# One drain of GpSimd in the middle of the mixture's last normalisation

## The chip, the cores and the metric

The program runs on one core of a Trainium2 chip. The metric is device time in microseconds (us) of one execution, from start to end on that core. The profile is of one further execution and counts from the first to the last recorded instruction. In it PE is the matrix engine (TensorE) and PEld its weight load, DVE is VectorE, ACT is ScalarE, POOL is GpSimd and SP is SyncE, which here only issues transfers. [...]

## The reference, cut to what matters

64 images of 96x96x3 are cut into 36 patches of 16x16x3 each, so there are 64 x 36 = 2304 tokens, each embedded into 192 numbers. Four blocks follow, each closed by "add the residual, then layer norm": causal attention with 12 heads, a pre-norm attention and MLP block, a second attention with a distance bias, and a mixture of experts. The change lies in the end of the last one:

```python
probs = softmax(x @ router_w);  gates, idx = top_k(probs, 2);  gates /= gates.sum()
routed = sum over the two chosen experts e of gate_e * (silu(x @ w_gate[e]) * (x @ w_up[e])) @ w_down[e]
shared = (silu(x @ ws_gate) * (x @ ws_up)) @ ws_down
alpha  = sigmoid(x @ sg_w + sg_b)
h = layernorm(h + alpha * shared + (1 - alpha) * routed)      # (v - mean) / sqrt(var + 1e-5)
```

The last line's layer norm is computed per token; its result is the output.

## The kernel before, in words

The program is a sequence of blocks of straight code: the embedding, the first attention, the second attention with the MLP, the third attention, and the mixture (`moe_stage`, the `with` of L1731). In each block every engine has its own list of instructions, and semaphores that are waited for and counted up order the lists against each other. At the end of a block every engine does a drain and meets the others at a barrier, in which POOL waits until the four others have arrived and then releases them. The instructions of this block end carry the line of the `with` that opened the block: L2434 (embedding), L371 (first attention), L2801 (second attention with the MLP), L2827 (third attention) and L1731 (mixture). After the second attention with the MLP, and again at the end of the program, `release` (L194 and L195) has POOL clear the semaphores that are no longer needed, with a short drain ahead of each clearing, and puts one more barrier behind it.

In the mixture the 2304 tokens are worked on in six groups of 384, that is of three tiles of 128. POOL has no arithmetic on the way of the experts: it scatters the tokens with indirect transfers, 18 for each of the two chosen experts (L1867), and then scatters the 43 tiles of expert results back into token order (L1872). SP reads these results back (L1813). POOL then adds the two rows of each token (`add_pair`, L1879), and DVE adds that to the accumulator, takes mean and variance, and writes variance plus 1e-5.

The end of the layer norm is cut between three engines. For the first five groups POOL computes the power -0.5 for three tiles in one instruction and a shift from it (`out_pow`, L1830 and L1833), ACT applies both (`normalise`, L2116), and SP stores the group (L1818). The order on POOL is written out by hand: the groups are numbered 0 to 5, `ahead` is 4, and the fifth group is number 4. Its residual needs the shared expert's second product from the matrix engine (L1952), which comes late, so POOL meets a wait ahead of `out_pow(4)`. The sixth group is done tile by tile: DVE takes the statistics of a tile (`finish_last`), POOL the power of it (`last_pow`, L1839), DVE applies mean and power (`normalise_last`, L2319), and SP stores the tile (L1822). SP waits for the landing of all stores before it goes to the block's end. POOL has no instruction behind the third `last_pow` but the block's end.

The order on POOL around the change:

```python
            for i in range(1, ahead):
                add_pair(i)
                out_pow(i - 1)
            out_pow(ahead - 1)
            out_pow(ahead)
            for t in range(3):
                last_pow(t)
```

Of the kernel before, what the change touches and what calls it, by code (L numbers as in the profile page):

```python
# [1713 lines left out]
def moe_stage(nc, kept, psum, ident, neg_half, name, rings, h_rows, rows_2, dst, w_gu, w_router, sg_bias, w_dn_shared,  # L1714
# [16 lines left out]
    with Sems(nc, name, kept) as S, ExitStack() as ctx:  # L1731
# [63 lines left out]
        @block.sync  # L1795
        def _(sp):
            for s in range(2):
                sp.wait_ge(S[f"rows_scattered{s}"], 16 * NT)
            sp.wait_ge(S["combined"], 3 * (ahead - 1))
            for j in range(SLOT_TILES):  # L1800
                if j == x_near:
                    sp.wait_ge(S["combined"], 3 * ahead)
                if j >= x_ring:
                    placed(sp, j - x_ring)
                sp.dma_start(x_in[j % x_ring][:, :], sorted_rows[j * P:(j + 1) * P, :]
                             ).then_inc(S[f"x_loaded{j % x_ring}"], 16)
            sp.wait_ge(S["residual_kept"], 2)
            sp.wait_ge(S["combined"], 3 * ahead)
            all_placed(sp)
            for i in late_order:  # L1810
                now = slice(3 * i, 3 * i + 3)
                for s, rows_ in enumerate((h_rows, rows_2)):
                    sp.dma_start(rows_[:, now, 0:D],  # L1813
                                 results[s * TOK + i * MW:s * TOK + (i + 1) * MW, :].rearrange("(t p) n -> p t n", p=P)
                                 ).then_inc(S[f"results_loaded{i}"], 16)
            for i in range(iters - 1):
                sp.wait_ge(S["y_ready"], 3 * i + 3)
                sp.dma_start(dst(i), acc[:, 3 * i:3 * i + 3, :]).then_inc(S["y_stored"], 16)  # L1818
            for t in range(3):
                n = 3 * (iters - 1) + t  # L1820
                sp.wait_ge(S["last_y_ready"], t + 1)
                sp.dma_start(dst(iters - 1)[:, t, :], acc[:, n, :]).then_inc(S["y_stored"], 16)  # L1822
            sp.wait_ge(S["y_stored"], 16 * (iters + 2))

        @block.gpsimd
        def _(pool):
            def out_pow(i):
                now = slice(3 * i, 3 * i + 3)
                pool.wait_ge(S["var_ready"], 2 * i + 2)
                nc.gpsimd.tensor_tensor(rstd[:, now], var_eps[:, now], neg_half[:, :], ALU.pow  # L1830
                                        ).then_inc(S["rstd_ready"], 1)
                pool.wait_ge(S["rstd_ready"], i + 1)
                nc.gpsimd.tensor_tensor(shift[:, now], minus_mean[:, now], rstd[:, now], ALU.mult  # L1833
                                        ).then_inc(S["shift_ready"], 1)

            def last_pow(t):
                n = 3 * (iters - 1) + t
                pool.wait_ge(S["last_var_ready"], t + 1)
                nc.gpsimd.tensor_tensor(rstd[:, n:n + 1], var_eps[:, n:n + 1], neg_half[:, 0:1], ALU.pow  # L1839
                                        ).then_inc(S["last_rstd_ready"], 1)  # L1840

            nc.gpsimd.memset(ones[:, :], 1.0).then_inc(S["ones_ready"], 1)
            nc.gpsimd.memset(upto_e[:, :, :], 1.0).then_inc(S["ones_ready"], 1)
            nc.gpsimd.iota(iota128[:, :], pattern=[[P, NT]], base=0, channel_multiplier=0,
                           allow_small_or_imprecise_dtypes=True)
            nc.gpsimd.iota(iota_tiles[:, :], pattern=[[1, SLOT_TILES]], base=0, channel_multiplier=0,
                           allow_small_or_imprecise_dtypes=True)
            pool.wait_ge(S["ones_ready"], 2)
            nc.gpsimd.affine_select(out=before_p[:, :], in_=ones[:, :], compare_op=ALU.is_gt, fill=0.0,
                                    base=0, pattern=[[1, P]], channel_multiplier=-1)  # L1850
            nc.gpsimd.affine_select(out=upto_e[:, :, :], in_=upto_e[:, :, :], compare_op=ALU.is_ge, fill=0.0,
                                    base=0, pattern=[[1, EXPERTS], [-1, EXPERTS]], channel_multiplier=0
                                    ).then_inc(S["constants_ready"], 1)
            for s, rows_ in enumerate((h_rows, rows_2)):
                nc.gpsimd.iota(rows_[:, :, D:D + 1].bitcast(U32), pattern=[[P, NT], [0, 1]], base=s * TOK,
                               channel_multiplier=1).then_inc(S["ids_placed"], 1)
                nc.gpsimd.memset(rows_[:, :, D + 2:ROW], 0.0).then_inc(S["ids_placed"], 1)
            for p in range(2):
                nc.gpsimd.memset(hid_b[p][:, :], 0.0).then_inc(S["hid_b_cleared"], 1)
            pool.wait_ge(S["ids_placed"], 4)  # L1860
            pool.wait_ge(pads_written, 32)
            pool.wait_ge(S["rows_copied"], iters)
            pool.wait_ge(S["weights_placed"], 2)
            for s, rows_ in enumerate((h_rows, rows_2)):
                pool.wait_ge(S["slot_ready"], s + 1)
                for t in range(NT):
                    nc.gpsimd.indirect_dma_start(  # L1867
                        out=sorted_rows, out_offset=bass.IndirectOffsetOnAxis(ap=slot[:, s, t:t + 1], axis=0),
                        in_=rows_[:, t, :], in_offset=None).then_inc(S[f"rows_scattered{s}"], 16)
            for j in range(SLOT_TILES):  # L1870
                pool.wait_ge(S["out_ready"], j + 1)
                nc.gpsimd.indirect_dma_start(  # L1872
                    out=results,
                    out_offset=bass.IndirectOffsetOnAxis(ap=x_in[j % x_ring][:, D:D + 1].bitcast(U32), axis=0),
                    in_=out[j % out_ring], in_offset=None).then_inc(S[f"result_placed{j % signals}"], 16)
            def add_pair(i):
                now = slice(3 * i, 3 * i + 3)
                pool.wait_ge(S[f"results_loaded{i}"], 32)
                nc.gpsimd.tensor_tensor(rows_2[:, now, 0:D], rows_2[:, now, 0:D], h_rows[:, now, 0:D], ALU.add  # L1879
                                        ).then_inc(S["results_added"], 1)  # L1880

            add_pair(0)
            add_pair(ahead)
            add_pair(ahead + 1)
            for i in range(1, ahead):
                add_pair(i)
                out_pow(i - 1)
            out_pow(ahead - 1)
            out_pow(ahead)
            for t in range(3):  # L1890
                last_pow(t)
# [1031 lines left out]
```

## Time and profile before

| | |
|---|---|
| time, median of three executions | 950.01 us (946.84 to 950.54) |
| span of the profiled execution, first to last instruction | 943.4 us |
| median less span: what lies around the span | 6.6 us |
| PE busy in the span | 835.2 us (89%) |
| DVE busy | 543.5 us (58%) |
| ACT busy | 459.1 us (49%) |
| POOL busy, by 471 instructions | 406.1 us (43%) |

The profile gives the span of its execution and no time of that execution beside it; the 6.6 us are the difference to the median of the three. Sequencer instructions, and so drains and barriers, are not in the busy times, so the table alone cannot show what a drain costs. They are seen in the answer that lists every instruction of one source line, and as waits of the other engines' queues. Each engine's slice of the timeline lists its working instructions in order of time with the idle time ahead of each.

### The profile page before, as it was taken

The page shows a single profiled execution, that of the slowest core. Times are in us where ns is not written, and L with a number is a line of the kernel's source. Part 1 is how long each engine was busy: PE and PEld are TensorE (multiplying, and loading weights), DVE is VectorE, ACT ScalarE, POOL GpSimd, SP SyncE. Part 2 cuts the span into 40 slices and gives each one's busy share as a digit, 9 for nine tenths or more (in the row PEclk, how much of TensorE's full clock was granted, in tenths as well). Part 3 has the DMA queues.
Part 4 walks back from the last instruction along what each step waited for, and adds up shares of the span by engine and source line. Part 5 has one row for each costly group of instructions (what it writes and reads, how often), then busy time and mean ns, then how long its engine had stood idle before and what let it go on. Part 6 is the DMA issues. An engine that isn't in the chain of part 4 may idle for free. (4 is left out here: it accounts for less than half of the span.)

```text
span 943.4 us, 20900 instructions
## 1 busy us (share of the span) xinstructions
PE 835.2 (89%) x7535; PEld 751.7 (80%) x7535; DVE 543.5 (58%) x1467; ACT 459.1 (49%) x1148; POOL 406.1 (43%) x471
## 2 busy tenths in 40 slices
PE   6999999999997999979999889988799159999985
PEld 5989998899985777768999867777589159899885
DVE  2145565455665888873834258988774012666563
ACT  1146555555552778843455357777361001455441
POOL 3434454334554434442422267778504720244451
PEclk9999999999999999987999979999899659999998
DMA  9710101111010321217000026332001211233161
GB/s 302 246 48 21 30 26 35 39 30 30 25 35 15 52 41 28 29 16 181 1 1 1 1 61 136 66 67 42 5 2 43 77 34 29 76 98 101 61 190 41
DMA packets 103492, 55.76 MB, mean 59 GB/s; under 512 B 67200, under 2 KB 94192, under 8 KB 103392
## 3 DMA queue, kind: packets, MB, share of 16 engines
q1 hardware_dynamic: 98384, 43.63, 19.0%
q0 software_dynamic: 3792, 7.84, 2.4%
q10 hardware_dynamic: 1216, 2.95, 1.0%
q8 instruction: 63, 1.03, 0.5%
q14 instruction: 37, 0.30, 0.1%
HBM read 29.81 MB, written 13.97 MB: 46 GB/s over the span
## 5 line engine op out<-in xcount | busy, mean ns | idle before, releaser
L931 POOL TENSOR_TENSOR attn_prob<-attn_prob,attn_recip 100x432 f32<-100x432 f32 x64 | 58.6, 915 | 75.1 <-DVE attn_recip L1310 74.8
L1872 POOL DMA_INDIRECT results<-moe_hid_shared x43 | 41.4, 962 | 92.0 <-ACT moe_hid_shared L2089 92.0
L450 POOL TENSOR_TENSOR attn_prob_x<-attn_prob,attn_recip 100x864 f32<-100x864 f32 x32 | 52.7, 1646 | 52.6 <-DVE attn_recip L759 52.6
L2064 ACT ACTIVATE moe_silu<-psum 128x384 f32<-128x384 f32 x36 | 17.6, 488 | 86.2 <-remote 45.4
L1596 ACT ACTIVATE mlp_hid<-psum,columns 128x384 f32<-128x384 f32 x72 | 38.1, 579 | 41.4 <-PE psum L96 41.4
L2244 DVE TENSOR_TENSOR moe_hid_shared<-psum,moe_silu 128x384 f32<-128x384 f32 x36 | 19.9, 554 | 59.8 <-remote 36.5
L1060 PEld LDWEIGHTS psum<-attn_prob_t,attn_values 108*64 108x64 f32 x1024 | 39.2, 142 | 12.3 <-ACT attn_prob_t L1179 7.8
L2479 PE MATMUL psum<-embed_w_tok,embed_patches 128*128 128x192 f32 x216 | 38.5, 338 | 10.0 <-DMA embed_w_tok<-in_tok_w 6.0
L1060 PE MATMUL psum<-attn_prob_t,attn_values 108*64 108x36 f32 x1024 | 41.5, 228 | 5.5 <-ACT attn_prob_t L1179 3.0
L1033 PE MATMUL psum<-attn_keys_a,attn_q_a 128*64 128x288 f32 x256 | 45.7, 436 | 0.0
L2479 PEld LDWEIGHTS psum<-embed_w_tok,embed_patches 128*128 128x128 f32 x216 | 36.5, 197 | 11.5 <-DMA embed_w_tok<-in_tok_w 6.0
L1172 ACT ACTIVATE attn_prob<-attn_prob 100x432 f32<-100x432 f32 x64 | 36.5, 571 | 16.6 <-POOL attn_prob L938 15.8
L1043 PE MATMUL psum<-ident,attn_prob 100*108 100x100 f32 x256 | 35.5, 263 | 9.7 <-POOL attn_prob L931 9.7
L103 PE MATMUL psum<-ring_a_hi,w_gu_a_hi 128*128 128x384 f32 x36 | 14.9, 415 | 32.3 <-issue 23.0
L1305 DVE TENSOR_REDUCE attn_row_sum<-attn_prob 100x12 f32<-100x432 f32 x64 | 38.1, 595 | 7.9 <-ACT attn_prob L1172 7.7
L1549 PE MATMUL psum<-mlp_w_dn_s,mlp_hid 128*128 128x192 f32 (+2 forms) x306 | 42.6, 290 | 0.0
L1549 PEld LDWEIGHTS psum<-mlp_w_dn_s,mlp_hid 128*128 128x128 f32 x306 | 42.0, 191 | 0.0
L436 POOL TENSOR_TENSOR attn_rstd<-attn_var_eps,neg_half 128x1 f32<-128x1 f32 x18 | 10.2, 568 | 71.4 <-DVE attn_var_eps L771 71.4
L686 ACT ACTIVATE attn_z_t<-psum 128x432 f32<-128x432 f32 (+2 forms) x32 | 16.2, 507 | 50.6 <-PE psum L566 50.5
L576 PE MATMUL psum<-w_o,attn_z_t 128*128 128x192 f32 x216 | 38.7, 329 | 0.9 <-ACT attn_z_t L686 0.6
L938 POOL TENSOR_TENSOR attn_prob<-attn_prob,attn_row_max 100x432 f32<-100x432 f32 x32 | 29.2, 912 | 24.0 <-DVE attn_row_max L1294 24.0
L553 PE MATMUL psum<-ident,attn_prob_x 100*72 100x100 f32 x384 | 38.4, 249 | 0.0
(470 smaller groups left out, 2834.0 us busy)
## 6 DMA issues: line engine op xcount, KB each, us to landing
embed_patches<-in_x SPq DMA_DIRECT2D x8, 768.0 KB, 23.2
sorted_rows<-mlp_pad_zeros SPq DMA_DIRECT2D x1, 4214.0 KB, 16.8
moe_hid_shared<-sorted_rows SPq DMA_DIRECT2D x43, 98.0 KB
attn_v<-attn_v_tok SPq DMA_DIRECT2D x16, 216.0 KB
attn_values<-attn_v_tok SPq DMA_DIRECT2D x96, 27.0 KB
side_raw_a<-in_w_gu_dram SPq DMA_DIRECT2D x8, 288.0 KB, 3.3
side_raw_b<-in_w_gu_dram SPq DMA_DIRECT2D x16, 144.0 KB, 3.4
h_rows<-results SPq DMA_DIRECT2D x6, 288.0 KB, 5.3
```

The source lines that it names most:

```text
L450: nc.gpsimd.tensor_tensor(prob_x[k % 2][:, :, :, :], prob[k % 3][:, :, :].rearrange("p h (a n) -> p h a n", a=1) .to_broadcast([QP, HEADS, ...
L553: last = nc.tensor.transpose(bank(3 + p)[0:UNIT, n * P:n * P + QP], prob_x[k % 2][:, 4 * p + n, :, :].rearrange("p a n -> p (a n)"), ident ...
L576: last = nc.tensor.matmul(out_ps, z_t[:, c, at:at + P], w_o[:, c, :], start=(c == 0), stop=(c == chunks - 1))
L931: nc.gpsimd.tensor_tensor(pr, pr, recip[k % 2][:, :].rearrange("p (h a) -> p h a", a=1) .to_broadcast([QP, HEADS, SEQ]), ALU.mult).then_in ...
L1033: last = nc.tensor.matmul(ps[64 * a:64 * a + 64, h0:h1, :], q[g % 2][:, at:at + 64], keys[g % 2][:, :, at:at + SEQ], start=True, stop=True)
L1060: last = nc.tensor.matmul(ps[r:r + 64, n // 2, a * SEQ:(a + 1) * SEQ], v[:, n, :], prob_t[k % 2][:, n, a, :], start=True, stop=True)
L1172: nc.scalar.activation(prob[k % 3][:, :, :], prob[k % 3][:, :, :], ACT.Exp).then_inc(S["exp_done"], 1)
L1305: nc.vector.tensor_reduce(row_sum[:, :], prob[k % 3][:, :, :], axis=AX.X, op=ALU.add).then_inc(S["sum_ready"], 1)
L1549: last = nc.tensor.matmul(bank(3 + t)[:, 0:w.shape[1]], hid_step(n)[:, t * MT:(t + 1) * MT], w, start=(n == 0), stop=(n == 17), skip_group ...
L1596: nc.scalar.activation(hid_step(n), bank(n % 3)[:, 0:MW], ACT.Gelu, bias=b_up[:, c:c + 1]).then_inc(S["gelu_done"], 1)
L1872: nc.gpsimd.indirect_dma_start(out=results, out_offset=bass.IndirectOffsetOnAxis(ap=x_in[j % x_ring][:, D:D + 1].bitcast(U32), axis=0), in ...
L2479: last = nc.tensor.matmul(out_bank(t), patches[:, t, c, :], w_tok[:, c, :], start=(c == 0), stop=(c == chunks - 1))
```

## The change

One instruction is added to POOL's list: a drain between `out_pow(3)` and `out_pow(4)`. [...] The added one carries no semaphore.

```diff
             for i in range(1, ahead):
                 add_pair(i)
                 out_pow(i - 1)
             out_pow(ahead - 1)
+            pool.drain()
             out_pow(ahead)
             for t in range(3):
                 last_pow(t)
```

Nothing is removed; the drain at the block's end stays.

## Rows read from the trace of the kernel before

**Rows 1.** Waits of SP's queue, 905 to 943: total us, times, longest.

```profile
SPq L1731 <- PEq L1731: 4.5, 1, 4.5
SPq L1731 <- DMA y<-moe_acc: 1.3, 1, 1.3
```

**Rows 2.** All of L1731: duration ns min/median/max, first and last start us.

```profile
L1731 POOLq EVENT_SEMAPHORE  x2: 17/17/17, 941.0 to 941.1; - x2
L1731 PEldq DRAIN  x1: 3115/3115/3115, 929.3 to 929.3; - x1
...
L1731 POOLq DRAIN  x1: 7118/7118/7118, 933.9 to 933.9; - x1
...
L1731 SPq COMPARE_BRANCH  x1: 33/33/33, 936.5 to 936.5; - x1
L1731 SPq DRAIN  x1: 7/7/7, 936.6 to 936.6; - x1
L1731 SPq EVENT_SEMAPHORE  x1: 17/17/17, 941.1 to 941.1; - x1
```

**Rows 3.** Last piece of the chain of waits: start us, us, what.

```profile
934.48 0.38 DVE moe_acc L2319
```

**Rows 4.** POOL's timeline: start us, us, instruction, idle before and releaser.

```profile
918.19 0.85 POOL L1830 TENSOR_TENSOR moe_rstd<-moe_var_eps,neg_half 128x3 f32<-128x3 f32 x1 [1.46 <-DVE moe_slot_f L2308]
919.12 0.20 POOL L1833 TENSOR_TENSOR moe_slot_f<-moe_slot_f,moe_rstd 128x3 f32<-128x3 f32 x1
928.50 0.85 POOL L1830 TENSOR_TENSOR moe_rstd<-moe_var_eps,neg_half 128x3 f32<-128x3 f32 x1 [9.18 <-DVE moe_slot_f L2308]
...
929.84 0.55 POOL L1839 TENSOR_TENSOR moe_rstd<-moe_var_eps,neg_half 128x1 f32<-128x1 f32 x1 [0.22 <-DVE moe_var_eps L2299]
...
933.90 0.54 POOL L1839 TENSOR_TENSOR moe_rstd<-moe_var_eps,neg_half 128x1 f32<-128x1 f32 x1 [1.40 <-DVE moe_var_eps L2299]
```

**Rows 5.** All of L2827, an earlier block's end.

```profile
L2827 POOLq DRAIN  x1: 657/657/657, 682.4 to 682.4; - x1
L2827 DVEq DRAIN  x1: 415/415/415, 683.0 to 683.0; - x1
L2827 SPq EVENT_SEMAPHORE  x1: 17/17/17, 683.6 to 683.6; - x1
```

**Rows 6.** POOL's timeline around that block's end.

```profile
682.39 0.55 POOL L925 TENSOR_TENSOR attn_rstd<-attn_var_eps,neg_half 128x1 f32<-128x1 f32 x1 [3.27 <-DVE attn_var_eps L1323]
683.64 0.21 POOL L1842 MEMSET moe_ones<- 128x128 f32 x1 [0.70 <-POOLq L2827]
```

**Rows 7.** All of L371, the first attention's end.

```profile
L371 POOLq DRAIN  x1: 652/652/652, 294.2 to 294.2; - x1
```

**Rows 8.** All of L194, the clearing of semaphores.

```profile
L194 POOLq DRAIN  x11: 58/83/163, 540.5 to 942.9; - x11
```

**Rows 9.** POOL's groups of instructions: busy us, mean ns, idle before.

```profile
L1872 POOL DMA_INDIRECT results<-moe_hid_shared x43 | 41.4, 962 | 92.0 <-ACT moe_hid_shared L2089 92.0
...
L1867 POOL DMA_INDIRECT sorted_rows<-h_rows,moe_slot x18 | 17.6, 977 | 37.4 <-DVE moe_slot L2213 32.2 <-issue 5.2
L1867 POOL DMA_INDIRECT sorted_rows<-rows,moe_slot x18 | 17.3, 963 | 5.5 <-issue 5.5
```

**Rows 10.** Busy us by stretch, then granted clock, DMA share, GB/s.

```profile
919.30:928.50 9.20, 9.20 (x58) 9.20 (x57) 3.24 (x13) 1.80 (x4) 0.02 (x2) 1.00 0.17 59
928.50:934.90 6.40, 3.84 (x24) 3.54 (x22) 4.09 (x15) 1.42 (x3) 2.69 (x5) 0.96 0.24 79
```

**Rows 11.** The same view around two earlier block ends.

```profile
41.30:43.60 2.30, 2.30 (x16) 2.30 (x15) 0.65 (x2) 0.00 (x0) 2.25 (x2) 1.00 0.00 0
...
682.30:683.00 0.70, 0.04 (x1) 0.00 (x0) 0.04 (x2) 0.00 (x0) 0.55 (x1) 1.00 0.00 0
```

**Rows 12.** Timeline of all engines: DVE at the sixth group.

```profile
930.43 0.42 DVE L2253 SCALAR_TENSOR_TENSOR moe_acc<-psum,moe_plus,moe_acc 128x192 f32<-128x192 f32 x1 [0.67 <-PE psum L1952]
930.76 0.37 DVE L2319 TENSOR_SCALAR moe_acc<-moe_acc,moe_picked,moe_rstd 128x192 f32<-128x192 f32 x1
```

**Rows 13.** POOL's timeline behind the last indirect transfers.

```profile
895.59 0.96 POOL L1872 DMA_INDIRECT results<-moe_hid_shared  x1 [0.82 <-ACT moe_hid_shared L2089]
901.84 1.43 POOL L1879 TENSOR_TENSOR rows<-rows,h_rows 128x576 f32<-128x576 f32 x1 [5.29 <-DMA rows<-results]
```

## The prediction

> **What bounds the kernel now.** I read the chain of waits first, and its end is the surprise: the last piece is DVE's third normalisation, over at 934.48 + 0.38 = 934.86 us [rows 3], while the span runs to 943.4. The chain does not name the last 8.5 us, because only sequencers work in them. So I went to the waits of SP's queue [rows 1] and to all instructions of L1731, the mixture's block end [rows 2]. SP issues the last store behind that normalisation, waits 1.3 us for its landing, and does its own drain at 936.6. Then it waits 4.5 us, the longest thing left in the program. The view puts that wait down to PE's sequencer; but PE's drain was over at 929.3 + 3.1 = 932.4, so it was another. It was POOL: its block-end drain starts at 933.9, lasts 7.118 us and ends at 941.0, and POOL's two barrier instructions (941.0 and 941.1) and SP's release (941.1) follow at once. From 936.6 to 941.0 nothing but this drain holds the end. What comes after it, to 943.4, is the clearing of semaphores and a second barrier.
>
> The second thing to see is why that drain is long. POOL's last power runs from 933.90 for 0.54 us [rows 4], so the drain covers that instruction and then another 941.02 - 934.44 = 6.58 us in which POOL shows no work. The third attention's block end has the same two steps: a power of 0.55 us at 682.39 and a drain of 657 ns over it [rows 5, 6], so about 0.1 us beyond the power. The first attention's end is alike, 652 ns [rows 7]. The eleven drains of L194 last 58 to 163 ns, and those of them that belong to the end of the program follow the long drain [rows 8]. What lies between the cheap drain at 682.4 and the long one at 933.9, and before none of the earlier cheap ones, are the 79 indirect transfers that POOL issues: 18 + 18 + 43 [rows 9]. I read the 6.5 us as a debt that these leave on POOL, which only a drain collects: 6.5 / 79 = 83 ns each, an estimate from rows 2, 4 and 9. POOL's additions and powers after the last indirect transfer did not pay it: the first, at 901.84, took 1.43 us [rows 13]. Nor did idle time: POOL stands still for 9.18 us ahead of the fifth group's power [rows 4], and the debt is there afterwards.
>
> **The change part by part.** One drain is added, nothing is moved or removed.
>
> The added drain. It is reached when the shift of the fourth group is done, 919.12 + 0.20 = 919.32. Behind it on POOL stands the fifth group's power, which before started at 928.50, released by DVE. The trace has no drain in this place, so its length is bounded: from below 0.04 to 0.16 us, as a drain with nothing to collect [rows 8], from above 7.12 us, the whole row of the long one, or 6.54 to 6.58 without the power inside it [rows 2, 4]. I take 6.55, since the same 79 transfers precede it and no drain lies between. It then ends at 919.32 + 6.55 = 925.87, and 2.6 us of the 9.18 us wait are left. Both ends of the bound are covered, so its cost is nothing; what hides it is the matrix engine's work on the shared expert, busy for all 9.20 us of that stretch, while POOL does 0.02 us [rows 10]. If the drain outlasted the 9.18 us, POOL's next idle time (0.22 us ahead of the first single-tile power [rows 4]) and DVE's reserve would take up a little: that power ends at 930.39 and DVE uses it at 930.76 [rows 4, 12], 0.37 us. From 9.18 + 0.22 + 0.37 = 9.8 us on, each further us would reach the last store.
>
> The block-end drain. It stays, and its new length is the one number that decides. Bounds: 0.1 us beyond the last power, as in rows 5 and 6, and 6.5 us beyond it, as now. I take the near end, because no indirect transfer lies between the two drains; only five instructions of the power and shift do, of the kind that precede the cheap drains. The drain then ends at 934.44 + 0.1 = 934.5.
>
> What is late next is SP: it arrives at 936.6 and does not move, because its path (power, normalisation, store, landing) holds no drain. SP is released about 0.15 us after the last engine arrives: at 682.4 DVE's drain ends at 683.0 + 0.415 = 683.4 and SP goes on at 683.6 [rows 5]. So 4.5 - 0.15 = 4.35 us of SP's wait go, and 0.15 stay; of POOL's 6.5 us the other 2.2 were under the last store anyway. The near end of the bound thus gives -4.35 us and the far end 0; a loss through the block-end drain is excluded, since it cannot collect more than now.
>
> The sum: span 943.4 - 4.35 = 939.05 us. Around the span lie 6.6 us to the median of 950.01, which I leave as they are: 945.7 us, or -0.46%.
>
> [...]
>
> **The rivals.**
>
> *The price belongs to each drain and is not a debt: no change, 950.0 us.* Then the added drain costs its 6.5 us in the wait, unseen, and the block-end drain costs them again. For it: there is only one long drain, so no row shows a second one with arithmetic between them. A mechanism for it lies in the traffic. At two early block ends, the embedding's at 41.3 and the third attention's, the transfer engines moved 0 GB/s [rows 11], while at the long drain SP's last stores were on their way (79 GB/s up to 934.9 [rows 10]), and POOL might wait for anybody's transfers. Against it: the last store has landed by 936.5 [rows 2], and the drain runs 4.5 us longer with no transfer there; and the L194 drains that follow are short.
>
> A second mechanism with the same result: the 6.5 us are a load of the drain's own code, and the five instructions between the drains displace it, so that it is paid twice; not displaced, it would give the 945.7 of the forecast. Of the chance below it has 0.02. No row shows a load, and a change of kind is not dear elsewhere: the first addition after the indirect transfers and the first instruction after a drain took 1.43 and 0.21 us [rows 13, 6]. [...]
>
> *The drain lasts longer in the middle than at the end: slower.* At 933.9 the other engines have all but stopped. At 919.3 the matrix engine runs without a gap, DVE and ACT work for 3.24 and 1.80 us, and transfers move 59 GB/s [rows 10]; if the collecting needs memory that these occupy, and is due in full at each drain, it could take double the 7.1 us, 14.2. That is 14.2 - 9.8 = 4.4 us beyond the point from which it decides, and with the block end as dear as now the time is 950.0 + 4.4 = 954.4, more if it more than doubles. Against it: POOL's power takes the same 0.85 us at 918.19 and at 928.50 beside these engines [rows 4], and the indirect transfers a mean of 962 to 977 ns in all three groups [rows 9]. If it doubled but was a debt, SP would be 4.4 us late and the saving of 4.35 would be used up: 950.1.
>
> *The change does nothing*, since the added drain collects less than the block end's (only part of the debt is due yet). All 79 transfers were issued by 896.6 [rows 13], 22.7 us before, and the addition at 901.84 works on their results [rows 13], so I see no part that could be late. The time would lie between 945.7 and 950.0.
>
> **How the numbers follow.** The forecast has 0.84; no change and the partial debt together 0.11; the longer drain 0.05. About 0.5%, 4.75 us, is what a measurement of this kernel can tell from no change, and my 4.35 us lie just inside it. The three executions shown differ by 3.7 us among themselves, so a median can fall 1 to 2 us to either side. Given the forecast, a little under half of that lies beyond 4.75 us: 0.45 x 0.84 = 0.38 for faster. The rest of the forecast (0.46), the no-change cases (0.11) and a fifth of the third rival (0.01) make 0.58 for the same, and 0.04 stay for slower. The range goes from 945.7 less 2.9 for the scatter of a median, 942.8, up to the no-change cases, 950.2.
>
> **What would show it.** In the changed kernel's trace a POOL drain of about 6.5 us stands at 919.3 and ends by 926; the fifth group's power still starts when DVE releases it; the block-end drain of L1731 lasts 0.65 us or so; SP's wait at L1731 falls from 4.5 to 0.2 us; the span is 939.0. I am wrong if the block-end drain is still near 7 us (the price is per drain), if the added drain is short (it collects nothing there), or if the fifth group's power waits for POOL itself instead of DVE.

## The result, and the profile after

The kernel with the drain takes 942.18 us (median of 22 executions, 935.13 to 947.09); the kernel before, run beside it, 946.29 us (22 executions, 939.69 to 951.55). The medians lie 4.1 us apart, 0.43%. The ratio over these executions is 0.9949, with a 95% interval of 0.9931 to 0.9967: a gain of 0.51%, or 4.8 us. The forecast was a gain of 4.35 us, 0.46%, and in us 945.7 with a range of 942.8 to 950.2. The gain was there; the time itself lies 0.6 us below the range.

The changed kernel's profiled execution has a span of 941.1 us and took 942.83 us. SP's waits (us in total, times, longest) and the mixture's block end show the step that the forecast hung on; they answer to [rows 1, 2]:

```profile
SPq L1731 <- DMA y<-moe_acc: 1.3, 1, 1.3
SPq L1731 <- PEq L1731: 0.2, 1, 0.2
```

```profile
L1731 POOLq DRAIN  x1: 641/641/641, 935.9 to 935.9; - x1
...
L1731 SPq DRAIN  x1: 7/7/7, 938.7 to 938.7; - x1
L1731 SPq EVENT_SEMAPHORE  x1: 17/17/17, 938.9 to 938.9; - x1
```

A q behind a name stands in these rows at drains, at the barrier's semaphores and at branches; the profile's page calls PEq PE's sequencer. The profile counts none of them as busy: in the kernel before, PE, PEld, DVE, ACT and POOL are busy for 0.00 us each from 934.9 to 943.4 us, and until 941.0 POOL's drain runs there.

SP's wait at the barrier falls from 4.5 to 0.2 us, and the block-end drain from 7118 to 641 ns. The 6.5 us have moved to the added drain (L1889). Below it POOL's timeline (start us, us, instruction, idle before), as in [rows 4]:

```profile
L1889 POOLq DRAIN  x1: 6773/6773/6773, 921.1 to 921.1; - x1
```

```profile
921.18 0.20 POOL L1833 TENSOR_TENSOR moe_slot_f<-moe_slot_f,moe_rstd 128x3 f32<-128x3 f32 x1
930.56 0.85 POOL L1830 TENSOR_TENSOR moe_rstd<-moe_var_eps,neg_half 128x3 f32<-128x3 f32 x1 [9.19 <-DVE moe_slot_f L2309]
```

The drain ends at 921.14 + 6.77 = 927.91, 6.54 us behind the shift; the fifth group's power is still released by DVE, 2.6 us later, after a wait of 9.19 us where it was 9.18. The last piece of the chain, as in [rows 3], is the same normalisation:

```profile
936.54 0.38 DVE moe_acc L2320
```

From its end to the end of the span it is 941.1 - 936.92 = 4.2 us, where it was 943.4 - 934.86 = 8.5: the 4.3 us. That the span itself is only 2.3 us shorter is no part of the change. The normalisation ends 2.06 us later in this execution, and it starts to be late in the first block: SP leaves the embedding's barrier at 52.4 us instead of 49.9.

### The profile page after: what moved, and what is told of

The parts are those of the page before. It is cut to its first block and busy times, and to the rows that moved or that the text cites. A ratio compares the mean times of both kernels' runs of the same rounds, so it can differ in the third digit from the quotient of the medians.

```text
span 941.1 us, 20901 instructions
## 1 busy us (share of the span) xinstructions
PE 834.9 (89%) x7535; PEld 752.3 (80%) x7535; DVE 547.7 (58%) x1467; ACT 459.0 (49%) x1148; POOL 405.6 (43%) x471
## 5 line engine op out<-in xcount | busy, mean ns | idle before, releaser
L2480 PE MATMUL psum<-embed_w_tok,embed_patches 128*128 128x192 f32 x216 | 40.4, 352 | 10.5 <-DMA embed_w_tok<-in_tok_w 5.9
L2480 PEld LDWEIGHTS psum<-embed_w_tok,embed_patches 128*128 128x128 f32 x216 | 39.1, 208 | 11.4 <-DMA embed_w_tok<-in_tok_w 5.9
L1033 PE MATMUL psum<-attn_keys_a,attn_q_a 128*64 128x288 f32 x256 | 46.2, 440 | 0.0
```

What stands on the lines that cost most here:

```text
L1033: last = nc.tensor.matmul(ps[64 * a:64 * a + 64, h0:h1, :], q[g % 2][:, at:at + 64], keys[g % 2][:, :, at:at + SEQ], start=True, stop=True)
L2480: last = nc.tensor.matmul(out_bank(t), patches[:, t, c, :], w_tok[:, c, :], start=(c == 0), stop=(c == chunks - 1))
```

## The experiments

All start from the changed kernel. "Beyond" is the time from the end of POOL's last instruction ahead of a drain to the end of the drain.

**Cutting the 79 transfers into 18, 18 and 43.**

```diff
                 for t in range(NT):
                     nc.gpsimd.indirect_dma_start(... sorted_rows ...)
+                pool.drain()
```

> The drain ahead of the fifth group's variance stays; one more drain stands behind each of the two sets of 18 scatters, so that the 79 indirect transfers are cut into 18, 18 and 43. Theory A (a debt of 83 ns for each transfer since the last drain): the first two drains last 18 x 0.083 = 1.5 us each, or until their last scatter has landed if that is later (some 2 us); the third, where the changed kernel had 6.54 us beyond the instruction before it, lasts 43 x 0.083 = 3.6 us; the block-end drain stays at 0.64. Time against the kernel before: -4.3 us, as the change. Theory B (a fixed sum of 6.5 us for any drain behind indirect transfers, whatever their number): 6.5 us at all three places. Theory C (one load or set-up in the whole program): 6.5 us at the first, about 0.1 at the others. B and C give the same time as A where the two early places are covered by POOL's 48 us wait behind the scatters.

The drain at the gap in this kernel:

```profile
L1890 POOLq DRAIN  x1: 3811/3811/3811, 915.6 to 915.6; - x1
```

```profile
915.65 0.19 POOL L1833 TENSOR_TENSOR moe_slot_f<-moe_slot_f,moe_rstd 128x3 f32<-128x3 f32 x1
```

It starts beside the shift and goes 3.58 us beyond it: theory A's number, and neither B's 6.5 nor C's 0.1. From the two lengths one transfer costs (6.54 - 3.58) / 36 = 82 ns, and what is left, 6.54 - 79 x 0.082, is under 0.1 us: there is no fixed sum. The block-end drain is 652 ns. Right behind a set of scatters the drain is longer than 82 ns for each of them:

```profile
746.07 0.96 POOL L1867 DMA_INDIRECT sorted_rows<-rows,moe_slot  x1 [2.91 <-issue]
```

POOL stands still for 2.9 us there, where 0.3 is the rule. By the trace the drain ends 2.2 us behind the end of the eighteenth scatter, where 18 x 82 ns would be 1.5. In the kernels further below, the drains behind sets of nine, six and three mostly end 1.8 to 2.0, 1.7 and 1.6 us behind the last scatter of the set, where 82 ns each would be 0.2 to 0.7, and a plain wait for the landing is over some 1.4 us behind it. At these places most of a drain's time is about that of the landing, and each scatter adds about 40 ns ((2.2 - 1.6) / 15, an estimate). So the price of 82 ns is shown for 43, 79 and 82 transfers, and not for short sets that have just been issued.

The time was a miss: 935.32 us (four executions) against 947.54 for the kernel before, ratio 0.9842 (0.9797 to 0.9888), some 12 us by the medians instead of 4.3. The tail accounts for 4.3 as before. The rest lies in the mixture's middle: the first result transfer starts 120.8 us behind SP's release from the third attention's barrier, where the kernels before and after have 128.1. This is followed up below.

**The drain without cover.** It stands in `for t in range(3)` ahead of `last_pow(2)` instead of ahead of `out_pow(4)`.

> The drain is moved from the 9.2 us wait to the place between the second and the third single-tile power of the last group, where POOL waits 1.4 us. Theory A (the debt is due at the first drain, the cover alone makes it free): the drain starts with the end of the second power and lasts 6.5 us beyond it, the third power starts 5.2 us later than without it (6.54 + 0.04 less the 1.4 us of waiting), the last normalisation and the last store go with it, and the block-end drain is short. The end is then 0.85 us later than in the kernel before and 5.2 us later than in the changed one: +0.1% against before. Rival (the sum of POOL's work is what counts, wherever the drain stands): the time of the changed kernel, -4.3 us.

948.94 us against 947.54, ratio 1.0006 (0.998 to 1.0032): the gain is gone, as theory A says. POOL's timeline shows where it went:

```profile
936.27 0.56 POOL L1839 TENSOR_TENSOR moe_rstd<-moe_var_eps,neg_half 128x1 f32<-128x1 f32 x1 [1.56 <-DVE moe_var_eps L2301]
943.46 0.54 POOL L1839 TENSOR_TENSOR moe_rstd<-moe_var_eps,neg_half 128x1 f32<-128x1 f32 x1 [6.63 <-issue]
```

The third power waits 6.63 us for "issue" instead of 1.40 us for DVE, 5.2 us more. SP waits 0.2 us at the barrier; the delay now sits ahead of the last store.

**The drain right behind the last result transfer**, ahead of `add_pair(0)`.

> The drain is moved to right behind the last of the 43 result transfers, ahead of the first addition, where POOL waits 5.3 us for results to be read back. Theory A: it starts as the last transfer's instruction ends, lasts 6.54 us, if the landing of that transfer (some 2 us later) is not awaited first, and 8 to 9 us if it is. The first addition starts 1.3 us late (or 3 to 4), and POOL catches up in the waits ahead of the next additions, 1.7 us together, so the end is as in the changed kernel (-4.3 us against before), or 1 to 2 us worse than that if the landing comes first. The block-end drain is 0.64 us. Rival (only a drain well after the landing collects): a short drain here and 6 to 7 us again at the block's end, time as before.

942.67 us, ratio 0.9949 (0.9922 to 0.9976): the same gain as the change. The drain (L1882, from 894.6, 7713 ns) goes 6.52 us beyond the last transfer's instruction, so the landing lies inside it and is not awaited first:

```profile
894.88 0.95 POOL L1872 DMA_INDIRECT results<-moe_hid_shared  x1 [0.83 <-ACT moe_hid_shared L2090]
902.46 2.81 POOL L1879 TENSOR_TENSOR rows<-rows,h_rows 128x576 f32<-128x576 f32 x2 [6.62 <-issue]
905.59 1.55 POOL L1879 TENSOR_TENSOR rows<-rows,h_rows 128x576 f32<-128x576 f32 x1 [0.32 <-DMA rows<-results]
```

The first addition is held by the drain, the third waits for its results again: POOL has caught up.

**Plain transfers from POOL.** POOL issues the stores of the first three groups ahead of the drain; SP's are left out.

> The stores of the first three groups of the output (plain transfers, 384 rows of 768 bytes each) are issued by POOL in the 9.2 us wait, directly ahead of the drain, instead of by SP. Theory A1 (the debt goes by transfers that POOL issues, of any kind): the drain collects 82 x 0.083, that is 0.25 us more, 6.8 us beyond the last instruction. Theory A2 (by rows: 79 x 128 = 10,112 rows make 0.65 ns a row): 1,152 rows more, 0.75 us more, 7.3 us. Theory A3 (indirect transfers alone leave a debt): 6.54 us as before. If the drain is then still running at the fifth group's power, that starts late by the excess, less than 1 us.

```profile
920.88 2.42 POOL L1892 DMA_DIRECT2D y<-moe_acc  x3
930.18 0.87 POOL L1831 TENSOR_TENSOR moe_rstd<-moe_var_eps,neg_half 128x3 f32<-128x3 f32 x1 [6.88 <-DVE moe_slot_f L2313]
```

The drain (L1893, 8310 ns from 921.76) ends at 930.07, 6.77 us beyond the third store's instruction: 0.23 us more for three transfers, 78 ns each. Theory A1 fits, and A2 (7.3) and A3 (6.54) do not: in this one run rows do not count, and plain transfers leave the same debt as indirect ones. The time was 942.40 us, one run, as in the changed kernel.

**What the drains among the scatters did.** In the changed kernel, between 718 and 800 us, the waits read (us in total, times, longest):

```profile
ACT moe_silu L2065 <- remote: 45.3, 4, 19.8
DVE moe_hid_shared L2245 <- remote: 36.4, 3, 17.6
```

"Remote" means that the profile finds no instruction that ended just before the wait did: by its records, the work waited for was over earlier. While POOL issues 36 scatters in one go, one every 1.27 us, ACT and DVE wait up to 20 us in this way and PE stands still for 31 us in three pieces (gaps of over 2 us from 34 us behind the barrier to the first result). The trace's semaphore records say where the delay sits: ACT and DVE start within 0.1 us of the update that they wait for, and the late thing is PE's update. Eight updates of the two semaphores that PE's gate and up matmuls raise are recorded 3.8 to 26.6 us behind the end that the profile gives the matmul, the others within 0.02 us of it. The profile's page calls the ends of matmuls modelled, so these records cannot tell a late matmul from a late signal.

To tell a pause of POOL from the drain's collecting, and to find how many scatters in a row are too many:

```diff
                     nc.gpsimd.indirect_dma_start(... sorted_rows ...)
+                    if t % 9 == 8:                                                  # nine; six: t % 6 == 5; three: t % 3 == 2
+                        pool.drain()                                                # or a wait:
+                        pool.wait_ge(S[f"rows_scattered{s}"], 16 * (t + 1))
```

*One wait for the landing behind each set of 18, no drain:*

> As the kernel with a drain behind each set of 18 scatters, but with a plain wait of POOL for the landing of the set in the place of each of those two drains. That kernel was 7.6 us faster than a drain at the gap alone accounts for: its first result transfer starts 120.8 us behind the third attention's barrier, where every kernel without those drains has 128.1. In those, while the 36 scatters run in one go, PE stands still for 8, 15 and 8 us and DVE and ACT start up to 10 to 20 us after what they wait for. Theory L (a pause until the transfers have landed is what helps): this kernel gains the same, first result at 121 us, -12 us against before, and the drain ahead of the fifth group's variance then collects all 79 again: 6.54 us. Theory D (the uncollected debt on POOL is what slows the others, so only a drain helps): first result at 128 us, -4.3 us against before.

*A drain after every nine, six, three:*

> A drain after every ninth scatter (four of them), the one ahead of the fifth group's variance stays. With 18 in one go PE's stalls began 13 us after the first scatter of a set, about 10 scatters in. If they come from transfers piled up in one go, nine at a time leave little of them: of the 31 us in which PE stood still in the kernel before nearly all go, the scatters end 34 + 4 x (9 x 1.265 + 2.5) = 89.6 us behind the barrier, the loads of the experts' rows start there instead of at 114, and the first result comes at about 104 us: -28 us against before with the tail's 4.3. If stalls come with every pause alike (a drain helps once, by shifting the second set), the gain stays at -12 us or is lost.

> A drain after every sixth scatter (six of them), the one ahead of the fifth group's variance stays. By the piling-up theory there are no stalls left, but the scatters take longer: they end 34 + 6 x (6 x 1.265 + 2.5) = 94.5 us behind the barrier and set the start of the experts' loads: first result at about 109 us, -23 us against before, that is 5 us behind the version with nine. By the other theory as there: -12 us at best.

> A drain after every third scatter (twelve of them). The scatters end 34 + 12 x (3 x 1.265 + 2.5) = 109.5 us behind the barrier by the lengths measured so far, and the experts' loads start there: first result at about 124 us, -8 us against before; no stalls of PE in the piling-up theory.

*A wait after every nine, and a wait with five fillings of an unused tile, one after the other, behind it:*

> The version with a drain after every ninth scatter, with a plain wait of POOL for the landing of the scatters so far in the place of each of these four drains. Theory D (only collecting clears what slows the others): the stalls of PE, DVE and ACT are back, about 25 to 30 us of standing still of PE, first result at 127 us behind the barrier or later, as with one such wait. Theory L (landing and a pause do it, nine at a time being few enough): first result at 99 us as with the drains.

> As the version that waits for the landing after every ninth scatter, with five short fillings of an unused tile, one after the other, behind each wait, so that POOL's pause between nines is about as long as with a drain: 3.5 us from the start of one nine's last scatter to the next nine's first, where the wait alone had 2.6. It separates what the version with waits left open: with waits the first result came 110 us behind the barrier, with drains 99, without either 128. Pause theory (the longer pause makes the difference): about 99 to 101 us. Collecting theory (the drain's work does): 110 us or a little more, with PE's stalls of about 11 us as in the version with waits.

| POOL's break in the scatters | its length, start to start | PE's gaps | first result behind the barrier | time | before beside it |
|---|---|---|---|---|---|
| none (changed kernel) | | 30.6 us | 128.1 us | 942.18 | 946.29 |
| wait at 18 | 2.6 us | 28.0 | 127.0 | 940.94, ratio 0.993 (0.9904 to 0.9956) | 946.72 |
| drain at 18 | 3.9 | 23.3 | 120.8 | 935.32, 0.9842 (0.9797 to 0.9888) | 947.54 |
| wait at each 9 | 2.6 | 10.8 | 110.1 | 920.27, one run | 949.14, one run |
| wait and fillings at each 9 | 3.7 | 4.2 | 100.1 | 914.03, one run | 949.14, one run |
| drain at each 9 | 3.5 | 2.3 | 99.3 | 913.99, 0.9647 (0.9609 to 0.9685) | 946.72 |
| drain at each 6 | 3.4 | 10.4 | 103.6 | 916.7, 0.9671 (0.9635 to 0.9707) | 946.72 |
| drain at each 3 | 3.3 | 23.8 | 116.3 | 930.76, one run | 946.72 |

POOL's timeline shows the first result transfer, in this order, of the changed kernel, of the one with drains at nine and of the one with fillings at nine (there SP leaves the barrier at 684.9, 684.6 and 684.0 us):

```profile
812.98 0.96 POOL L1872 DMA_INDIRECT results<-moe_hid_shared  x1 [48.44 <-ACT moe_hid_shared L2090]
```

```profile
783.92 0.96 POOL L1874 DMA_INDIRECT results<-moe_hid_shared  x1 [12.93 <-ACT moe_hid_shared L2092]
```

```profile
784.14 0.96 POOL L1879 DMA_INDIRECT results<-moe_hid_shared  x1 [10.62 <-ACT moe_hid_shared L2097]
```

The wait at 18 spoke for theory D, the waits at nine for neither, and the last experiment settles it against D: with fillings in place of the drains, and so with nothing collected, a pause of the same length gives the same 100 us. It is POOL's break that helps, not the collecting. The drain ahead of the variance then had all 79 to collect again, 6.54 us beyond.

One rival stands untested: that the length of a break does not count, but only over how much time the scatters are spread. From the start of the first to the end of the last they take 45.6, 46.8, 48.1, 49.7, 52.9 and 52.4 us in the first six rows of the table, and PE's gaps shrink almost in that order. No run spaces the scatters evenly, which would separate the two.

In the rows at six and three PE's gap is one piece (10.4 and 23.8 us) at the end of the scatters, the wait for them; the late updates are gone. The three versions with drains at nine, six and three came out 5 to 8 us faster than forecast, and the wait at nine between its two theories. In the kernel with nine, the stretch of the scatters reads, in busy us of PE, PEld, DVE, ACT and POOL, then granted clock, DMA share and GB/s (the first fence is the changed kernel's):

```profile
719.00:765.00 46.00, 20.50 (x96) 18.85 (x96) 5.64 (x14) 2.17 (x5) 34.87 (x36) 0.71 0.22 77
```

```profile
718.60:771.00 52.40, 46.16 (x265) 44.24 (x265) 13.56 (x30) 7.91 (x16) 34.82 (x36) 1.00 0.20 68
```

PE works 46.2 of 52.4 us instead of 20.5 of 46.0. Its granted clock stays at 1.00; in the changed kernel it is 0.71 on average, because it fell from 1.00 to 0.50 at 738 us, while PE stood still in the first of its gaps, and was 0.50 from there to 765. The transfers move at 68 instead of 77 GB/s. This version is 33 us faster than the kernel before, where the change alone gives 4 to 5.

**Is the drain at the gap still worth its place there?** The version with nine without it:

> The version with a drain after every ninth scatter, without the drain ahead of the fifth group's variance. The block-end drain then has 43 transfers to collect. By the debt theory it lasts 3.58 us beyond the last power (43 x 0.082 + 0.07) instead of 0.08; SP's arrival at the barrier, 2.2 us behind that power, covers the first part, so SP waits 1.4 us more than the 0.2 us of the version with both, 1.5 to 1.6 in all, and the end is 1.4 us later behind the last normalisation (5.6 instead of 4.2). A rival by which the drain's length itself is what counts would have 3.5 us there.

```profile
SPq L1731 <- PEq L1731: 1.5, 1, 1.5
```

```profile
L1731 POOLq DRAIN  x1: 4157/4157/4157, 907.4 to 907.4; - x1
```

The block-end drain goes 3.58 us beyond the power, but SP waits 1.5 us, and the end is 5.6 us behind the last normalisation instead of 4.2, both as forecast: what SP's last store covers of a drain costs nothing. The time was 915.74 us, one run, against 913.99 with the drain at the gap.

## Why the prediction was right or wrong

- *The debt.* Right for the numbers of transfers that the sum needed, and now measured from two lengths: 82 ns for each transfer that POOL issued since its last drain; 43 make 3.58 us, 79 make 6.54, 82 make 6.77. The estimate was 83. What I had from one long drain could as well have been a fixed sum; the split shows that it is not. Right behind 3 to 18 scatters the drains are longer than this price, mostly 1.6 to 2.2 us.
- *The added drain.* Taken as 6.55 us and covered; measured 6.54, with 2.6 us of the wait left. It is as long there, beside working engines, as in the late place and at the end, so the rival of a longer drain is out, and so is that of a debt only partly due. (The lower bound of 0.04 us is not in [rows 8], whose shortest drain is 0.058 us, but that of POOL's two drains of L195, 40 ns each; the sum does not use it.) That the cover makes it free, and not the drain itself, shows in the version without cover, where the same 6.54 us cost the whole gain.
- *The block-end drain.* Taken as 0.1 us beyond the power, measured 0.07. The rival of a price per drain is out: in the changed kernel the last stores move at this drain as before, and it is short. So is a load of code, since the price goes with the number of transfers.
- *What is late next.* SP, 0.2 us of wait left: as forecast.
- *Where it failed.* The mechanism and the saving held; what failed is the term that turns the span into a time, "Around the span lie 6.6 us to the median of 950.01, which I leave as they are". The span was of one execution and the median of three others. What lies around the span is 1.7 to 1.9 us, by the changed kernel's 22 executions, each of which gives both (942.83 less 941.1 in the profiled one), and also by 35 executions of the kernel before that ran beside the experiments. So some 4.9 of the 6.6 us were a difference between executions. By that the profiled execution of the kernel before took about 943.4 + 1.7 = 945.1 us, and the 950.01 belonged to a draw of three whose median lies 3.7 us above the median of 22. The same -4.35 us on 945.1 would have given 940.8, and on 946.29 941.9, against 942.18. One execution scatters with a standard deviation of 3.4 us over these 22, so a median of three with some 2.3 (an estimate): that the draw lay so high was in part bad luck. But I had noted that the three differ by 3.7 us and then allowed 2.9 us below, all of it around a base that was itself off by more than that.
- *The bound of 0.5%.* The gain came out 0.51% by the ratio, just beyond the line that I saw it just inside of, and 0.43% by the medians; the ratio's interval (0.33% to 0.69%) holds both.

An idle POOL is not enough for its drain to end, if idle means no instruction in the profile: its drains go 3.58 to 6.77 us beyond the last instruction where it had issued 43 to 82 transfers since the drain before, and 0.07 to 0.08 us at the block ends where it had issued none.

Open: why 18 scatters in a row make PE's updates, and with them DVE and ACT, late, by which path, and why 43 result transfers about 2.0 us apart, with up to 79 uncollected, do not (in the kernel before, PE is busy for 82 of the 84 us in which they are issued). A fetch of instructions does not end these waits: in the changed kernel they end between 731 and 770 us, and the trace has no instruction transfer that starts between 723 and 776. The table bounds the rest: breaks of 3.5 us at every ninth are enough, one at the eighteenth is not, and 2.6 us is too short; it fits as well that a scatter every 1.5 us on average is enough.

## What to carry to other kernels

Where the chain of waits ends ahead of the span, read the rows with a q (POOLq, SPq) behind it: drains and barriers are in no busy time (0.00 us for the five engines in the last 8.5 us here). A drain on GpSimd is paid by the number of transfers that it issued since the last one (82 ns each here, for 43 to 82 of them), so put one into a wait that is long enough; gain and loss are counted against the engine that arrives next, not against the drain's length (in the version with nine and none at the gap, 3.58 us of it moved the end by 1.4). Do not add a span of one execution and a median of others: forecast the difference, and let the range of the time cover the scatter of its base.

## What the runs showed of the hardware that I had not expected

While GpSimd issued 36 scatters of 128 rows, 1.27 us apart, ACT and DVE waited up to 20 us each for updates of PE's semaphores that came up to 26.6 us behind the recorded ends of their matmuls, and PE stood still for 31 us, with the transfer engines at a 0.22 share. A pause of 3.5 us after every nine takes 29 us off the way to the first result. The profile shows no work that accounts for these waits, and the view of waits names them only as "remote".

A drain on GpSimd costs 82 ns for each transfer issued since the drain before it, where 43 to 82 were issued, and none of this time shows as busy (0.00 us of POOL from 934.9 to 941.0 us in the kernel before). Neither 9.18 us of idle time nor additions and powers paid it, since 6.54 us were still due after them, and it is paid once: behind the added drain the block end's goes 0.07 us beyond the power.
